# Graph attention on one core: transposes and products of a group in one round, the merge as a shared product, rescaling on VectorE

## The diff under test

`zs` leaves SBUF and becomes `psE` in PSUM; the attention weights of the score product are copied once into PSUM (`wa_v` in `psM`). TensorE turns all eight pieces of a window and multiplies the same window in the same round, with slots fixed at build time, and `psG` has one bank. The merge is one product of `psG` with both columns of `half` into `psE` and one addition for both blocks; VectorE instead of ScalarE rescales `acc`, right after. `LAG` goes from 3 to 2, a slot is released by a semaphore step after its own product, window counts are read for ten supertiles at a time, and several waits and register moves go.

```diff
-LAG = 3
-BEHIND = 2
+LAG = 2
+LEAD = 3
-        zs = sb("zs", [P, ST])
-        alpha = sb("alpha", [P, LAG + 1, 2])
+        alpha = sb("alpha", [P, 2])
+        picked = sb("picked", [P, 2, 3])
+        psE = ps("psE", [P, ST])
-        psG = ps("psG", [P, 2, 512])
-        psR = ps("psR", [P, 512])
+        psG = ps("psG", [P, 512])
-        wa_v = wa[:, :].rearrange("p (k f) -> p k f", f=F)[:, 0:3:2, :]
+        wa_v = psM[:, 0:2 * F].rearrange("p (k f) -> p k f", f=F)
...
 # SyncE, GpSimd
-                sp.wait_ge(v_free[s], k + (1 if s >= RING - BEHIND else 0))
+                sp.wait_ge(v_free[s], k)
-                        pool.wait_ge(v_free[s], freed)
+                        pool.wait_ge(v_free[s], k)
...
 # ScalarE
+            nc.scalar.copy(wa_v, wa[:, :].rearrange("p (k f) -> p k f", f=F)[:, 0:3:2, :]).then_inc(wa_copied, 1)
-                act.wait_ge(tr[i], G)
-                act.wait_ge((agg_half, agg_done)[i], G)
+                act.wait_ge(tr[i], g)
                 nc.scalar.copy(pT[:, i, :], psT[:, i, :]).then_inc(pt[i], 1)
-            def rescale(G):
-                act.wait_ge(merged, G)
-                for i in range(2):
-                    row = accv[:, bass.ds(bb + i, 1), :].rearrange("p a f -> p (a f)")
-                    last = nc.scalar.mul(row, row, alpha[:, bass.ds(sl, 1), i])
-                last.then_inc(scaled, 1)
...
-                    weights_out(G, 1)
-                    rescale(G)
+                    weights_out(0)
+                    weights_out(1)
...
-                    nc.scalar.activation(zs[:, :], um[:, :], ACT.Exp, bias=ebias[:, 1:2], scale=SLOPE)
+                    nc.scalar.activation(psE[:, :], um[:, :], ACT.Exp, bias=ebias[:, 1:2], scale=SLOPE)
                     nc.scalar.activation(zb[:, :], um[:, :], ACT.Exp, bias=ebias[:, 0:1]).then_inc(e_done, 1)
-                    weights_out(G, 0)
...
 # VectorE
-                for i in range(2):
-                    row = accv[:, bass.ds(bb + i, 1), :].rearrange("p a f -> p (a f)")
-                    last = nc.vector.scalar_tensor_tensor(row, psG[:, bass.ds(bk, 1), 0:AW].rearrange("p a f -> p (a f)"), half[:, bass.ds(tb, 1), i], row, ALU.mult, ALU.add)
-                nc.vector.tensor_tensor(e1[:, :], zb[:, :], zs[:, :], ALU.max).then_inc(mx_done, 1)
+            shares = psE[:, 0:2 * AW].rearrange("p (k w) -> p k w", k=2)
+                nc.vector.tensor_tensor(e1[:, :], zb[:, :], psE[:, :], ALU.max).then_inc(mx_done, 1)
+            def share_out(tb):
+                dve.wait_ge(agg_done, g)
+                nc.vector.tensor_tensor(shares, psG[:, 0:AW].unsqueeze(1).broadcast_to((P, 2, AW)),
+                                        half[:, bass.ds(tb, 1), :].rearrange("p a k -> p (a k)").unsqueeze(2).broadcast_to((P, 2, AW)), ALU.mult).then_inc(merged, 1)
+            def merge(bb):
+                dve.wait_ge(merged, g)
+                nc.vector.tensor_tensor(accv[:, bass.ds(bb, 2), :], accv[:, bass.ds(bb, 2), :], shares, ALU.add).then_inc(added, 1)
+            def rescale(bb):
+                dve.wait_ge(added, g)
+                nc.vector.tensor_tensor(accv[:, bass.ds(bb, 2), :], accv[:, bass.ds(bb, 2), :], alpha[:, :].unsqueeze(2).broadcast_to((P, 2, AW)), ALU.mult)
...
+                    weigh()
+                    nc.vector.tensor_tensor(picked[:, :, :], node[:, bass.ds(b, 2), :],
+                                            half[:, ts, :].rearrange("p a k -> p (a k)").unsqueeze(2).broadcast_to((P, 2, 3)), ALU.mult).then_inc(wn0, 1)
+                    nc.vector.tensor_tensor(wnode[:, :], picked[:, 0, :], picked[:, 1, :], ALU.add)
+                    share_out(tb)
+                    merge(bb)
+                    rescale(bb1)
...
 # TensorE
+            def window(s):
+                pe.wait_ge(mx_done, g)
+                turn(0)
+                turn(1)
+                pe.wait_ge(merged, g)
+                pe.wait_ge(pt[0], g)
+                multiply(0, s)
+                pe.wait_ge(pt[1], g)
+                multiply(1, s).then_inc(agg_done, 1)
+                pe.reg_add(g, g, 1)
...
                 if ahead:
-                    nc.tensor.transpose(psR[0:32, 0:P], ident[:, 0:32], ident[:, :]).then_inc(v_free[(s - BEHIND) % RING], 1)
-                    pe.load(coming, trip[0:1, bass.ds(2 * t + 3, 1)])
+                    pe.wait_ge(agg_done, g)
+                    pe.sem_inc(v_free[s], 1)
```

More of the change, by code:

```diff
@@ L148, in graph_attention @@
         dst_t = raw[:, 0:TC * ST].rearrange("p (c e) -> p c e", c=TC)
+        psE = ps("psE", [P, ST])
         psS = ps("psS", [P, ST])
         psT = ps("psT", [P, 2, 512])
-        psG = ps("psG", [P, 2, 512])
-        psR = ps("psR", [P, 512])
+        psG = ps("psG", [P, 512])
         psM = ps("psM", [P, 512])
-        wa_v = wa[:, :].rearrange("p (k f) -> p k f", f=F)[:, 0:3:2, :]
-        xT_y = psM[:, 0:P]
-        y_out = psM[:, P:2 * P]
+        wa_v = psM[:, 0:2 * F].rearrange("p (k f) -> p k f", f=F)
+        xT_y = psM[:, P:2 * P]
+        y_out = psM[:, 2 * P:3 * P]
         w_in = sem("w_in")
@@ L303, in _ @@
                 load_ef(s, s)
-            for n in range(2, LAG + 2):
+            for n in range(2, LEAD):
                 store_scores(n, n % 2)
@@ L331, in _ @@
                 step(TURNS - 1, s)
-            for s in range(RING - LAG - 2):
-                n = full - RING + LAG + 2 + s
+            for s in range(RING - LEAD):
+                n = full - RING + LEAD + s
                 store_scores(n, n % 2)
@@ L429, in _ @@
             act.wait_ge(w_in, 16 * 6)
+            nc.scalar.copy(wa_v, wa[:, :].rearrange("p (k f) -> p k f", f=F)[:, 0:3:2, :]).then_inc(wa_copied, 1)
             act.wait_ge(wt_ready, 1)
-            nc.scalar.copy(wneT[:, :], psG[0:F, 0, 0:P]).then_inc(wt_copied, 1)
+            nc.scalar.copy(wneT[:, :], psG[0:F, 0:P]).then_inc(wt_copied, 1)
             act.wait_ge(wz_ready, 1)
-            nc.scalar.copy(wz[:, :], psG[:, 0, P:P + F]).then_inc(wz_copied, 1)
+            nc.scalar.copy(wz[:, :], psG[:, P:P + F]).then_inc(wz_copied, 1)
             for c, (b, n) in enumerate(chunks):
@@ L452, in _ @@
             g = act.alloc_register("g_act")
[L453 to L458, removed]
@@ L481, in pass_on, with weights_out @@
[L481 to L488, removed]
+            coming = [act.alloc_register(f"coming_count_act{i}") for i in range(RING)]
+            act.reg_mov(g, 1)
+            def weights_out(i):
+                act.wait_ge(tr[i], g)
+                nc.scalar.copy(pT[:, i, :], psT[:, i, :]).then_inc(pt[i], 1)
@@ L490, in supertile @@
             def supertile(k, s, ahead):
                 t = RING * k + s
[L492 to L495, removed]
+                windows = act.snap(coming[s], min_val=1, max_val=NB)
                 if ahead:
@@ L508, in supertile @@
-                    rescale(G)
-                    act.wait_ge(nn_done, G)
+                    weights_out(0)
+                    weights_out(1)
+                    act.wait_ge(nn_done, g)
                     nc.scalar.activation(ebias[:, :], wnode[:, :], ACT.Identity, bias=nn[:, 0:1], scale=-1.0).then_inc(ebias_done, 1)
[L511 to L514, removed]
@@ L515, in supertile @@
-                    nc.scalar.activation(zs[:, :], um[:, :], ACT.Exp, bias=ebias[:, 1:2], scale=SLOPE)
+                    act.wait_ge(ebias_done, g)
+                    nc.scalar.activation(alpha[:, :], half[:, bass.ds(t, 1), :].rearrange("p a k -> p (a k)"), ACT.Exp, scale=ebias[:, 2:3])
+                    nc.scalar.activation(psE[:, :], um[:, :], ACT.Exp, bias=ebias[:, 1:2], scale=SLOPE)
                     nc.scalar.activation(zb[:, :], um[:, :], ACT.Exp, bias=ebias[:, 0:1]).then_inc(e_done, 1)
-                    weights_out(G, 0)
@@ L532, in _ @@
             with act.Fori(YT, TURNS) as k:
+                counts(k)
                 for s in range(RING):
                     supertile(k, s, True)
-            act.wait_ge(y_ready, PAIRS + 1)
+            act.wait_ge(y_ready, PAIRS + 2)
             nc.scalar.copy(y1[:, NB:NB + 2, :].rearrange("p b f -> p (b f)"), y_out).then_inc(y_copied, 1)
+            act.load(coming[0:1], trip[0:1, 2 * NT - 1:2 * NT])
             supertile(TURNS, 0, False)
[L538 to L545, removed]
+            weights_out(0)
+            weights_out(1)
             act.sem_inc(z_copied, 2)
@@ L585, in _ @@
             nc.vector.memset(node[:, NB:NB + 1, 0:2], 0.0)
-            nc.vector.memset(alpha[:, :, :], 1.0)
+            nc.vector.memset(alpha[:, :], 1.0)
             nc.vector.memset(slopes[:, 0:1], -1.0)
@@ L659, in _ @@
             dve.wait_ge(wz_copied, 1)
-            nc.vector.memset(psG[:, :, :], 0.0).then_inc(agg_done, 1)
-            nc.vector.memset(pT[:, :, :], 0.0).then_inc(pt_clear, 1)
-            nc.vector.memset(zs[:, :], 0.0)
+            nc.vector.memset(psG[:, :], 0.0).then_inc(agg_done, 1)
+            nc.vector.memset(psE[:, :], 0.0)
```

(173 more changed lines are left out.)

75 lines of the change are left out of this document (21 added, 54 removed).

## What the kernel has to compute

```python
h_src, h_dst = nfeats[src], nfeats[dst]
e = leaky_relu(concat([h_src, h_dst, efeats]) @ W_attn + b_attn, 0.01)[:, 0]
m = concat([h_src, efeats]) @ W_ne
ex = exp(e - segment_max(e, dst)[dst])
alpha = ex / segment_sum(ex, dst)[dst]
z = segment_sum(alpha[:, None] * m, dst)
out = relu(concat([nfeats, z]) @ W_out)
return layernorm(x + out)
```

## The kernel as it stood

| what | value |
| --- | --- |
| median of 3 runs | 4334.49 us |
| profiled execution, its own time | 4323.82 us |
| profiled execution, span | 4322.0 us |
| GpSimd busy | 3280.0 us, 76% |
| VectorE busy | 2632.9 us, 61% |
| ScalarE busy | 2235.2 us, 52% |
| TensorE matmul busy | 2082.2 us, 48% |
| mean granted clock of TensorE | 0.679 |
| chain that ended last | GpSimd 75%, issue 23%, TensorE 1%, VectorE 1% |
| first and last gather start | 4.3 us, 4211.5 us |
| DMA engines, mean rate | 146 GB/s |

### Its profile

The page is one execution under the profiler, slowest core; times in us unless marked ns, Lnnn a source line. Parts: engine busy times, 40 slices in busy tenths (PEclk is TensorE's granted clock), DMA queues, the critical chain, the costliest instruction groups (busy, mean ns, idle before and its releaser), DMA issues.

```text
span 4322.0 us, 65300 instructions
## 1 busy us (share of the span) xinstructions
PE 2082.2 (48%) x10260; PEld 1955.7 (45%) x10261; DVE 2632.9 (61%) x5260; ACT 2235.2 (52%) x4123; POOL 3280.0 (76%) x3149
## 2 busy tenths in 40 slices
PE   2554544444544444444444554444445444454446
PEld 2554444444444444444444444444444444444446
DVE  7656555565555656556655665666656555565666
ACT  3655555555555555555555555555555544555553
POOL 7777777777777777777777777777777777777772
PEclk9767777666666666666666666666666666666666
DMA  6555545454554445445445444455555444444441
GB/s 160 164 146 152 149 144 148 141 149 151 149 148 146 147 147 147 147 147 150 150 147 148 152 149 147 147 147 150 150 146 154 147 145 142 144 149 148 149 138 40
DMA packets 409572, 628.94 MB, mean 146 GB/s; under 512 B 208412, under 2 KB 208796, under 8 KB 409332
## 3 DMA queue, kind: packets, MB, share of 16 engines
q1 hardware_dynamic: 296164, 519.51, 37.1%
q0 software_dynamic: 100096, 102.60, 11.6%
q10 hardware_dynamic: 13072, 4.80, 0.6%
HBM read 621.58 MB, written 4.81 MB: 145 GB/s over the span
## 4 chain that ended last, share of the span: by engine, by line
POOL 75%; issue 23%; PE 1%; DVE 1%; POOLq 1%; ACT 0%; DMA 0%; ACTq 0%; DVEq 0%
POOL V L373 74%; PE psS L952 0%; POOLq L390 0%; PE psT L945 0%; POOLq L381 0%; DVE y L818 0%; DVE mean L811 0%; DMA srcs<-in_src_dram 0%; PE psG L872 0%; DVE var L808 0%; DMA V<-in_x_dram,srcs 0%; ACT dbc L561 0%; DVE y L821 0%; DVE e L705 0%; DVE y L798 0%
## 5 line engine op out<-in xcount | busy, mean ns | idle before, releaser
L373 POOL DMA_INDIRECT V<-in_x_dram,srcs x3128 | 3255.1, 1041 | 955.6 <-issue 953.0
L866 PE MATMUL psT<-ident,e 128*128 128x128 f32 x3136 | 830.9, 417 | 2179.5 <-DVE e L705 2179.5
L866 PEld LDWEIGHTS psT<-ident,e 128*128 128x128 f32 x3136 | 616.0, 219 | 2302.1 <-DVE e L705 2302.1
L872 PE MATMUL psG<-V,pT 128*128 x6288 | 1360.2, 388 | 0.0
L872 PEld LDWEIGHTS psG<-V,pT 128*128 128x128 f32 x6288 | 1310.8, 305 | 0.1
L631 DVE TENSOR_TENSOR prod<-V,wa 128x512 f32<-128x512 f32 x782 | 507.5, 690 | 942.5 <-DMA V<-in_x_dram,srcs 886.7
L510 ACT ACTIVATE ebias<-wnode,nn 128x3 f32<-128x3 f32 x391 | 116.0, 297 | 1808.6 <-DVE nn L752 1808.6
L636 DVE TENSOR_REDUCE u<-prod 128x8 f32<-128x1024 f32 x391 | 477.0, 1220 | 35.1
L705 DVE TENSOR_TENSOR e<-zb,zs 128x1024 f32<-128x1024 f32 x392 | 478.9, 1222 | 1.9 <-ACT zb L516 1.7
L746 DVE CUSTOM_DVE_ANT_0 um<-ubc,psS 128x1024 f32<-128x1024 f32 x391 | 477.2, 1220 | 0.4 <-ACT psS L506 0.4
L468 ACT COPY pT<-psT 128x512 f32<-128x512 f32 x785 | 446.9, 569 | 3.8 <-PE psG L872 3.8
(11 more groups left out here) (97 smaller groups left out, 613.9 us busy)
## 6 DMA issues: line engine op xcount, KB each, us to landing
ubc<-scores SPq DMA_DIRECT2D x391, 512.0 KB
dbc<-in_dst_dram SPq DMA_DIRECT2D x390, 512.0 KB, 4.0
V<-in_edge_attr_dram SPq DMA_DIRECT2D x390, 256.0 KB
V<-in_x_dram,srcs POOLq DMA_INDIRECT x3128
scores<-u SPq DMA_DIRECT2D x391, 4.0 KB
srcs<-in_src_dram SPq DMA_DIRECT2D x390, 4.0 KB
out_dram<-y SPq DMA_DIRECT2D x12, 256.0 KB
xt<-in_x_dram ACTq DMA_DIRECT2D x6, 448.0 KB, 13.1
```

The costliest lines, as they stand in the source:

```text
L373: nc.gpsimd.indirect_dma_start(Vx[0:n, s, j, 0:F], None, x[:, :], bass.IndirectOffsetOnAxis(ap=srcs[0:n, s, j:j + 1], axis=0)).then_inc(h_ ...
L866: last = nc.tensor.transpose(psT[:, i, j * P:(j + 1) * P], e1[:, :].rearrange("q (p j) -> q j p", j=J)[:, 4 * i + j, :], ident[:, :])
L872: last = nc.tensor.matmul(psG[:, bass.ds(bk, 1), 0:AW].rearrange("p a f -> p (a f)"), pT[:, i, j * P:(j + 1) * P], V[:, bass.ds(sv + XW * ...
```

## A guess before measuring

The prediction took GpSimd's indirect gathers to bound the loop: 4,334 - 291 (gather delays removed) + 25 (rescaling) - 5 (shorter drain) = 4,063 us. It predicted 4,060 us, range 4,000 to 4,150.

## On the chip

The kernel now needs 7.0% less time.

The median went from 4335.42 us (8 runs, 4330.56 to 4339.21) to 4031.17 us (8 runs, 4026.09 to 4034.18): a ratio of 0.9298, 95% interval 0.9287 to 0.9308, 304 us less. The profiled execution's span went from 4322.0 to 4026.8 us, 295.2 us less; that execution of the kernel before took 4323.82 us, 11.6 us under its median, so the spans lie some 9 us closer together than the medians.

A forecast was written before the change was run, and what follows sets the result against it.

The forecast's parts named there:

- GpSimd bounds the loop: In the loop, GpSimd issues 3,128 indirect gathers, busy 1,041 ns each on average, about 305 ns of issue between them.
- the other engines have room: VectorE waits 2.88 us for gathered rows in the supertile shown, so engines other than GpSimd have that much to spare.
- a gather is held at its start: A VectorE operation with both inputs in SBUF delays a gather at its start; one with an input in PSUM does not.
- The row on which the prediction rested the second half: Timeline row of a gather that took 0.94 us beside the accumulation reading `psG`, cited for PSUM inputs not delaying gathers.
- the whole new order of turns, products, merge and rescaling: Rival in the experiments: this reordered work gives the gain, about 4,031 us even with operands back in SBUF; no chance given.
- most of 303 us: Gather time above the 944 ns median, 3,128 x 97 ns; moving operands to PSUM should remove 291 us.
- the prologue: Part before the loop that keeps its products of SBUF operands; some 12 us of the gathers' excess time stays there.
- The rescaling on VectorE: New multiplication of `acc` by `alpha`, 0.35 us each, meets a gather's start once in four windows, adding some 25 us.
- The drain: Time from the start of the last gather to the end of the span, forecast as maybe 5 us shorter.
- The strongest counter-case: Turn, copy, exponentials and weighing become serial, over 11 us per supertile; about 4,550 us at 11.3 us; slower given 0.06.
- the ring: Serial turn, copy, exponentials and weighing between TensorE, ScalarE and VectorE, expected to take roughly 8.5 us per supertile.

## Looking back

### Why the prediction was right

The main cause of the measured outcome: GpSimd's gathers set the pace of the kernel, and two kinds of large VectorE operations with both inputs in SBUF held them up for 300 us in all: the larger exponential (the maximum of the two exponentials `zb` and `zs`) and the score products (the rows `V` times the weights `wa`). The change moved one input of each to PSUM, and the gathers' time fell from 3255.1 to 2965.1 us, which with a drain behind the last gather shorter by 5.2 us is the whole difference of the profiled spans (295.2 us). In runs, 4335.4 became 4031.2 us, a ratio of 0.9298 (0.9287 to 0.9308).

What was predicted, point by point:

- That GpSimd bounds the loop, and the other engines have room. It held: the chain was 75% GpSimd's before and is 73% after, and the idle time between gathers is 955.6 us in both traces. VectorE still waits 639.2 us for gathered rows, 1.6 us per supertile (the 1,024 edges of eight gathers). The room before was read from one supertile, 2.88 us; over the whole trace it was 886.7 us, 2.3 us per supertile.
- That a gather is held at its start by a VectorE operation with two SBUF inputs, and not by one with an input in PSUM. Shown: with the small-slope exponential (`zs`) alone moved to PSUM, in the old order of work, the kernel took 4107.6 us, 218.1 us less than the 4325.7 us beside it (it keeps only half of the values of `zs`, for want of room, and compares both halves of `zb` with them); with both operands put back into SBUF in the changed kernel it took 4278.6 us, 247.5 us more than with the change. In the eight traces, every gather that started inside one of these two large operations, at least 0.05 us behind its start and over 0.2 us before its end, was held where both inputs were in SBUF, and none where one was in PSUM. The row on which the prediction rested the second half could not show it: that gather started at 2002.06, before the accumulation from PSUM began at 2002.15. The inference was luckier than its evidence, though the same trace had better: 359 gathers started inside the maximum of scores and distance penalty (`um`), one input of which is in PSUM, over 0.2 us before its end, and none was held.
- That the whole new order of turns, products, merge and rescaling is not where the gain comes from. It holds for the most part: with both operands in SBUF the new order was 1.2% faster than before (52.6 us). Of that, 43.2 us are seen in the two spans: 39.3 us because the larger exponential held the gathers for less long (176.9 against 218.4 us), and 4.0 us of drain. What the new order is worth once no gather is held stays open, as no run has the old order with both operands in PSUM and no added wait.
- The sizes. Removing "most of 303 us" was forecast as 291 us, with 12 us left in the prologue; about 2.4 us of holds were left there, and only some 3 us had been there before. The rescaling on VectorE was to give back 25 us, a gather met in one window of four, and gave back 11.3 us: 75 gathers in 391 windows, held by 0.15 us each, though the operation took 0.43 us and not 0.35. These two terms make up the 24 us between the forecast gathers (266 us less) and the measured ones (290.0 us less), and most of the 29 us between 4,060 and 4,031 us. The drain was forecast as 5 us shorter and was 5.2 us shorter.
- The strongest counter-case, a serial ring between TensorE, ScalarE and VectorE that becomes longer than eight gathers. It did not occur: a supertile takes 10.0 us on average (the gathers start from 4.2 to 3921.5 us, for 391 supertiles), of which VectorE waits 1.6 us for rows, so by estimate the ring takes about 8.4 us where 8.5 was expected. The danger was real: in the old order with both operands in PSUM and a wait added that cost VectorE 1.25 us per supertile, one turn of the ring took 10.27 us in one stretch of the trace (10.6 us on average, from the gathers' starts), the chain went over to VectorE, and of the gain only 0.84% was left (4294.9 us), though no gather was held.

What the prediction did not see is that the two holds need not be independent. In the old order, moving the small-slope exponential alone brought 218.1 us and moving the weights alone 139.5 us, together 357.6 us, more than the change as a whole (304 us). With the weights moved the larger exponential, itself unchanged, held the gathers for 174.5 us instead of 218.4: a hold shifts the later gathers, and so the moment at which the next VectorE operation meets one. In the new order the two steps did add up: putting `zs` back cost 169.6 us, putting the weights back 78.0 us, both together 247.5 us.

The Trainium skill, SBUF — State Buffer, section "Who interferes with whom", states that a VectorE instruction with two SBUF inputs contends with a GpSimd instruction that reads SBUF, and that the loser blocks until the other is done. This case's traces agree where VectorE came first: a gather held by the larger exponential ended 0.8 us after that operation, wherever inside it the gather had started. The same section tells of a probe in which an elementwise operation on two tensors did not stall a DMA, and infers that making its descriptors needs only the write side of the shared ports. The gathers here, whose row numbers lie in SBUF, were stalled, by 300 us in all; whether they were held while reading these numbers or while making descriptors, no run shows.

### What to carry to other kernels

When GpSimd's indirect gathers set the pace, compare their mean with their median: a gap (here 1,041 against 944 ns) is time in which something holds them, and the timeline shows which operation ends a fixed time before the long ones do. Look then at VectorE's large operations with two SBUF inputs and put one input of each into PSUM; VectorE itself need not become faster, and may do more work. Make room in PSUM without a new wait in the ring, and don't rely on a sum of what single holds cost, since each can shift the moment of the next.

### What the runs showed of the hardware that was not expected

- The hold is sharp, not a slowing: held gathers ended about 0.81 us after the VectorE operation's end, while gathers that were already running when an operation began took their usual 0.94 us. In the kernel before, 236 gathers were running when a larger exponential began, and none took over 0.98 us. In the changed kernel with `zs` back in SBUF, the gather at 2002.97 ran beside a larger exponential that began at 2003.45:

```profile
2002.97 0.94 POOL L372 DMA_INDIRECT V<-in_x_dram,srcs  x1 [0.30 <-issue]
...
2003.45 1.22 DVE L656 TENSOR_TENSOR e<-zb,zs 128x1024 f32<-128x1024 f32 x1 [0.50 <-DVE u L597]
```

- VectorE lost next to nothing on its side: the larger exponential took 1,222 ns on average before and 1,222 ns after, where it held no gather; a score product took 690 and 684 ns.
- The hold goes by the single instruction: a gather that started inside the first of two score products, which follow each other at once, was let go at the end of the first. In the kernel before, the one that started at 2005.81 ended at 2007.16, 0.81 us after the end of the first product at about 2006.35.
- Moving one of two contended operands can bring more than its own share: moving the weights alone, in the old order, brought 139.5 us, though their products had held the gathers for 81.6 us.
